# Setup of a gated cross-attention and expert block: table loads, small weights and POOL's first work in another order

**Profile.** The page is one execution under the profiler, slowest core; times in us unless marked ns, Lnnn a source line. Parts: engine busy times, 40 slices in busy tenths (PEclk is TensorE's granted clock), DMA queues, the critical chain, the costliest instruction groups (busy, mean ns, idle before and its releaser), DMA issues.

```text
span 518.9 us, 12517 instructions
## 1 busy us (share of the span) xinstructions
PE 457.2 (88%) x4795; PEld 374.1 (72%) x4795; DVE 411.9 (79%) x722; ACT 365.3 (70%) x649; POOL 272.3 (52%) x273
## 2 busy tenths in 40 slices
PE   3346779999999999999988787899999999999994
PEld 2225557788878888788877676688888888888882
DVE  1344788888898888988888765588889988988996
ACT  3325888888878888788877563667767777677772
POOL 3567788889889999899888654440000000000000
PEclk9996999999999999999999987999999999999997
DMA  4690000000000000000000000050200500320020
GB/s 99 223 303 9 17 17 16 3 16 18 17 17 4 16 18 18 3 2 4 1 3 3 1 3 1 3 162 1 103 2 0 184 0 0 94 88 0 0 81 21
DMA packets 24616, 20.38 MB, mean 39 GB/s; under 512 B 6923, under 2 KB 19014, under 8 KB 24566
## 3 DMA queue, kind: packets, MB, share of 16 engines
q1 hardware_dynamic: 23862, 19.35, 12.6%
q0 software_dynamic: 128, 0.20, 0.3%
q10 hardware_dynamic: 576, 0.13, 0.1%
HBM read 18.56 MB, written 1.11 MB: 38 GB/s over the span
## 4 chain that ended last, share of the span: by engine, by line
PE 53%; POOL 16%; ACT 14%; DVE 14%; issue 2%; DMA 1%; DVEq 0%; ACTq 0%; POOLq 0%
PE ps_q L981 7%; PE ps_q L982 7%; PE ps_q L983 7%; PE ps_t L1031 6%; POOL b_sh L456 5%; PE ps_y L1117 5%; DVE b_mx L781 4%; DVE b_sh L778 3%; DVE a_ss L773 3%; PE ps_t L982 3%; PE ps_t L983 3%; PE ps_s L982 3%; PE ps_s L983 3%; PE ps_t L981 3%; PE ps_s L981 3%
## 5 line engine op out<-in xcount | busy, mean ns | idle before, releaser
L732 DVE TENSOR_TENSOR hid_lo<-hid,hid_hi 128x512 fp32r<-128x512 f32 x128 | 87.9, 691 | 17.7 <-ACT hid_hi L534 15.4
L506 POOL TENSOR_TENSOR y_v<-y_mv,eps 128x4 f32<-128x4 f32 x3 | 0.6, 199 | 128.6 <-DVE y_mv L900 128.6
L543 ACT ACTIVATE hid<-ps_s,cols 128x512 f32<-128x512 f32 x62 | 42.7, 689 | 23.4 <-PE ps_s L983 21.1
L543 ACT ACTIVATE hid<-ps_t,cols 128x512 f32<-128x512 f32 x62 | 42.6, 689 | 20.6 <-PE ps_t L983 20.6
L981 PE MATMUL ps_q<-hid_hi,w_hi 128*128 128x512 f32 x128 | 50.8, 397 | 0.1
L982 PE MATMUL ps_q<-hid_lo,w_hi 128*128 128x512 f32 x128 | 50.7, 396 | 0.0
L983 PE MATMUL ps_q<-hid_hi,w_lo 128*128 128x512 f32 x128 | 50.4, 394 | 0.0
L456 POOL TENSOR_TENSOR b_sh<-b_sh,b_mx 128x1024 f32<-128x1024 f32 x16 | 30.5, 1905 | 26.3 <-DVE b_mx L781 26.3
L534 ACT CAST hid_hi<-hid 128x512 fp32r<-128x512 f32 x64 | 39.8, 621 | 5.6 <-PE ps_q L983 0.3
L1117 PE MATMUL ps_y<-wo_s,b_aT 128*128 128x128 f32 x256 | 33.5, 287 | 6.0 <-ACT b_aT L682 5.2
L1031 PE MATMUL ps_t<-cst,a_qk 128*128 128x128 f32 x256 | 34.3, 278 | 3.0 <-DVE a_qk L844 3.0
(11 more groups left out here) (205 smaller groups left out, 1410.0 us busy)
## 6 DMA issues: line engine op xcount, KB each, us to landing
gate_rows<-gates_dram SPq DMA_DIRECT2D x32, 256.0 KB, 4.8
w_whole<-in_L_ffn_w_dram SPq DMA_DIRECT2D x8, 512.0 KB, 7.1
x_in<-in_x_dram SPq DMA_DIRECT2D x16, 64.0 KB, 1.8
c_in<-in_ctx_dram SPq DMA_DIRECT2D x16, 64.0 KB, 1.9
m_in<-in_mask_BxSxS_if_dram SPq DMA_DIRECT2D x32, 32.0 KB, 2.1
out_dram<-y_all SPq DMA_DIRECT2D x3, 256.0 KB, 2.5
wqkv_whole<-in_L_ffn_Wq_dram SPq DMA_DIRECT2D x1, 512.0 KB, 3.9
wqkv_whole<-in_L_ffn_Wk_dram SPq DMA_DIRECT2D x1, 512.0 KB, 4.5
```

What stands on the lines that cost most here:

```text
L543: act.activation(hid[:, k % RING, :], hid_bank(g, k), ACT.Gelu_apprx_tanh, bias=cols[:, ROW_B1 + k:ROW_B1 + k + 1]).then_inc(hid_done, 1)
L732: dve.tensor_tensor(hid_lo[:, k % RING, :], hid[:, k % RING, :], hid_hi[:, k % RING, :].bitcast(F32), ALU.subtract).then_inc(lo_done, 1)
```

**Starting point.**

| | before |
|---|---|
| median of 3 runs | 520.14 us |
| profiled execution, its own time | 520.72 us |
| its span in the trace | 518.9 us |
| busy share PE / DVE / ACT / POOL | 88% / 79% / 70% / 52% |
| PE busy in 0-60 us, by stretches of 5 us | 0.00, 1.53, 3.45, 4.19, 0.00, 1.17, 4.51, 0.04, 4.22, 3.04, 3.49, 3.53 us |
| PE busy in 90-150 us | 57.94 of 60 us |
| granted PE clock, 35-50 us | 0.68, 0.64, 0.71 |

**Computes.**

```python
def _L0_xattn_ref(query_tokens, key_or_value_tokens, mask, Wq, bq, Wk, bk, Wv, bv, Wo, bo):
    ...  # 16 heads of 8: einsum projections, scores / sqrt(8), mask, softmax, Wo
def _L0_ffn_ref(x, ln_g, ln_b, Wq, Wk, Wv, q_scale, k_scale, Wo, gate_w, gate_b, w1, b1, w2, b2):
    h = layernorm(x, ln_g, ln_b)
    ...  # q, k, v = h @ Wq, Wk, Wv (16 heads of 64), q and k l2-normed and scaled
    logits = jnp.einsum('bhid,bhjd->bhij', q, k) * QK_SCALE
    ...  # causal softmax, times v, @ Wo
    h = layernorm(out, ln_g, ln_b)
    gate = jax.nn.softmax(h @ gate_w + gate_b, axis=-1)
    hid = jax.nn.gelu(jnp.einsum('bsd,edf->bsef', h, w1) + b1)
    exp_out = jnp.einsum('bsef,efd->bsed', hid, w2) + b2
    moe = jnp.einsum('bse,bsed->bsd', gate, exp_out)
    return layernorm(moe, ln_g, ln_b)
x = x + jnp.tanh(g_xattn[0]) * _L0_xattn_ref(_layernorm(x, axis=-1), ctx_1024, mask, ...)
x = x + jnp.tanh(g_ffn[0]) * _L0_ffn_ref(_layernorm(x, axis=-1), ...)
```

**Modification.** ACT loads the exponential table first; tanh, with its table and the return to the exponential one, moves from before the first tile to step 3. The cross-attention's key and value weights are issued by SP behind the query weight instead of by ACT. POOL makes the first two residuals at step 4 behind the first subtraction of maxima, the third behind the normalisation of tile 3, and the low part of the key weight (slice 1) stands ahead of that normalisation.

```diff
@@ sync
-            sp.dma_start(xw[:, 0, :], xwq).then_inc(xw_in, 16)
+            for j, w in enumerate((xwq, xwk, xwv)):
+                sp.dma_start(xw[:, j, :], w).then_inc(xw_in, 16)
@@ gpsimd, body(t), has(t, 4): after x_sh -= x_mx
                 if t == 4:
+                    pool.wait_ge(bias_made, 2)
+                    keep_x(0)
+                    keep_x(1)
                     low(wqkv_lo, wqkv, wqkv_hi, slice(0, 1), wqkv_high, 1, wqkv_low)
...
-                if t == 3:
-                    pool.wait_ge(bias_made, 2)
-                    keep_x(0)
...
-                if has(t, 2) and t > 2:
+                if t == 4:
+                    low(wqkv_lo, wqkv, wqkv_hi, slice(1, 2), wqkv_high, 2, wqkv_low)
+                if has(t, 2) and t > 4:
                     keep_x(t - 2)
                 if has(t, 1):
                     done(pool, "x_rstd", n[1])
                     pool.tensor_scalar(x_n[:, :], x_in[:, (t - 1) % INB, :], x_mv[:, 0:1], x_ln[:, 1:2], ALU.subtract,
                                       ALU.mult).then_inc(s["x_normed"], 1)
+                if t == 4:
+                    keep_x(2)
...
-                if t == 4:
-                    low(wqkv_lo, wqkv, wqkv_hi, slice(1, 2), wqkv_high, 2, wqkv_low)
@@ scalar
-            act.dma_start(xw[:, 1, :], xwk).then_inc(xw_in, 16)
-            act.dma_start(xw[:, 2, :], xwv).then_inc(xw_in, 16)
+            act.preload_act_table_set("natural_log_exp_and_others")
             act.wait_ge(setup_dve, 5)
...
-                if t == 0:
-                    act.wait_ge(tanh_in, 32)
-                    act.activation(tanh_g[:, :], gates_in[:, :], ACT.Tanh).then_inc(tanh_made, 1)
-                    act.preload_act_table_set("natural_log_exp_and_others")
...
                 if t == 3:
+                    act.wait_ge(tanh_in, 32)
+                    act.activation(tanh_g[:, :], gates_in[:, :], ACT.Tanh).then_inc(tanh_made, 1)
+                    act.preload_act_table_set("natural_log_exp_and_others")
                     high(wqkv_hi, wqkv, slice(0, 1), wqkv_in[0], wqkv_high)
                     high(wqkv_hi, wqkv, slice(1, 2), wqkv_in[1], wqkv_high)
```

**Outcome.** New time over old: 0.9917, so faster.

With the change the kernel took 515.9 us (median of 6 runs, 513.85 to 517.54) where it took 520.03 us before (519.87 to 520.49): a ratio of 0.9917, 95% interval 0.9900 to 0.9933. The profiled execution took 513.85 us, the fastest of the six, and its span is 512.0 us against 518.9 us. So the trace shows more gain (6.9 us) than the median (4.1 us), and both sizes have to be explained.

A forecast was written before the change was run, and what follows sets the result against it. The prediction took the fill to be bound by a chain through all engines, with POOL's fixed order putting setup first; gains of 1.9 + 2.6 = 4.5 us, minus 0.1 for friction, gave 515.7 us, range 514.2 to 518.0.

The forecast's parts named there:

- The fill, the first 60 us: First 60 us: a chain through all engines, with POOL's fixed order, bounds the fill; whatever it gets shorter comes off the end.
- The table loads taken from the first tile's path: ACT before the first tile: removing the tanh table load at 4.56 us and its return is worth little.
- the first maxima come 0.5 us later: First tile: small vectors, delayed almost 1 us on SP, make the maxima end near 19.9 us instead of 19.35 us.
- The first subtraction follows the maxima at once: POOL, first tile: without residuals and a normalisation ahead, the subtraction comes 2.9 us earlier than 22.83 us.
- Two residuals of 0.45 us behind it: POOL behind the first subtraction: with both residuals there, first inverse-sum pass and first residual stream come 1.9 us earlier.
- The key's low part and a normalisation fit into POOL's wait: POOL, tile 0: 2.31 us and 0.78 us go into a 4.41 us wait, so a_n starts 2.6 us earlier.
- The sum, 4.5 us less 0.1: Whole kernel: 1.9 + 2.6 = 4.5 us is carried to the end, minus 0.1 for friction.
- The strongest way to the other side: Fill: tanh stop, two table loads and later small vectors delay the first exponential; 521.5 us; chance of slower 0.06.

**Why the prediction was right.**

The forecast was 515.7 us (514.2 to 518.0); measured were 515.9 us. The main cause of the gain is POOL's order in the fill of the pipeline: with only POOL's program changed the kernel took 515.02 us, with only ACT's and SP's programs changed 520.09 us, against 520.38 us before in the same comparison. POOL's first subtraction of maxima no longer stands behind residuals and a normalisation (22.80 us before, 19.60 us after), and `a_n` of tile 0, the normalisation of its rows between the two attentions, no longer behind the low part of the key's weight (39.11 and 34.83 us).

1. *The fill, the first 60 us, is bound by POOL's order, and what it loses comes off the end.* Right. From tile 2's residual stream (`x_all`, the rows behind the first attention) to tile 15's passed 214.5 us before (68.27 to 282.80) and 214.5 us after (62.65 to 277.15), and between 214.5 and 214.6 us in each of four more kernels (POOL's order alone, ACT's and SP's parts alone, the whole change with the key's low part put back, and the whole change with filler matmuls on PE); from the first result of an expert (`y_T`) to the end 178.7 us before and 178.6 us after. Nothing of a later start was made up in these two stretches. The step between them, from tile 15 to the experts, was not as steady (point 6): with ACT's and SP's parts alone tile 15 came 0.87 us later than before and the first `y_T` 0.10 us earlier.

2. *The table loads taken from the first tile's path are worth little, and the first maxima come 0.5 us later.* Right in direction; the delay was 0.17 us (19.35 to 19.52 us). The first normalisation moved from 8.01 to 4.77 us, but PE turned its rows only 0.80 us earlier, since it turned weights until 8.10 us and needed the mask's DMA, and then stood 0.77 us for the small vectors that SP had issued 0.91 us later.

3. *The first subtraction follows the maxima at once, 2.9 us earlier.* Right: it moved from 22.80 to 19.60 us, 3.2 us, because the maxima were less late than put.

4. *Two residuals of 0.45 us behind it leave 1.9 us for the second pass of the softmax (times the inverse sum) and the first residual stream.* Near, with two errors that nearly cancel; by its own terms the forecast's sum is 2.9 - 0.9 = 2.0 us. The second pass came 1.66 us earlier, the stream 1.81 us. The subtraction gained 0.3 us more than put and the residuals took 0.87 us, but POOL also waited 0.68 us for `tg_bo` (the output bias times tanh of the gate), which the forecast did not have: 3.20 - 0.68 - 0.87 = 1.65 us. On DVE `tg_b`, another such product, stands ahead of `tg_bo`. It was 0.28 us long before and now took 1.96 us, from 19.62 to 21.58 us, while POOL's subtraction ran from 19.60 to 21.50 us. With POOL's order alone it took 1.96 us too, and with ACT's and SP's parts alone, where POOL stood idle then, 0.28 us.

5. *The key's low part and a normalisation fit into POOL's wait, so that `a_n` comes another 2.6 us earlier.* Right: `a_n` moved from 39.11 to 34.83 us, 4.28 us, of which 1.81 us came with the stream and 2.47 us in this step. With the low part alone put back behind the third residual, `a_n` began at 36.73 us and the kernel took 517.40 us.

6. *The sum, 4.5 us less 0.1, reaches the end.* Right in the medians: the sum at `a_n` is 4.28 us and the medians differ by 4.1 us. That these agree to 0.2 us is in part luck, since the six executions spread over 3.7 us and the 95% interval of the ratio leaves a gain between 3.5 and 5.2 us. The profiled execution gained 6.9 us, and the other 2.6 us are no work that the change took away. They lie in two places where PE's clock differed between the traced executions.

   In the first place, from tile 0's `a_n` to tile 1's stream passed 13.41 us before and 12.07 us in that execution, but 13.60, 13.56, 13.55 and 13.41 us in those four kernels. In the chains of waits PE's transposes of tile 1 and the scores behind them took 2.15 us there (1.09 + 1.06), against 3.61 us before (1.97 + 1.64) and 3.78 us with POOL's order alone (1.89 + 1.89). Where they lie, the granted clock was 0.84 in 40 to 45 us and 1.00 in 45 to 50 us after, 0.71 in 45 to 50 us before, and 0.77 in 45 to 50 us with POOL's order alone.

   In the second, the step from the last tile to the experts (tile 15's stream to the first `y_T`), passed 57.43 us before, 56.23 us after, and 56.26, 56.46, 56.35 and 57.94 us in the four. Between 295 and 335 us the granted clock, in stretches of 5 us, fell to 0.63 to 0.73 in three stretches in each of the two long ones (before, and with the filler matmuls). In the four short ones it fell to 0.66 in one stretch or to 0.80 to 0.86 in two. ACT's and SP's parts alone, which gained nothing, are among the short ones: this part goes with the clock of the traced execution and not with the change. The rows, granted clock behind the five engines' busy times, then the DMA share and GB/s; first three stretches of the kernel before, then three of the kernel after:

```profile
300.00:305.00 5.00, 5.00 (x88) 4.88 (x84) 4.53 (x7) 4.22 (x7) 2.66 (x3) 0.69 0.00 0
315.00:320.00 5.00, 2.61 (x12) 2.64 (x13) 3.03 (x5) 2.24 (x3) 2.42 (x2) 0.67 0.00 0
320.00:325.00 5.00, 4.39 (x24) 3.82 (x22) 0.89 (x3) 2.37 (x5) 0.82 (x4) 0.65 0.00 0
...
300.00:305.00 5.00, 3.91 (x84) 3.13 (x83) 1.26 (x3) 2.94 (x7) 2.21 (x2) 1.00 0.01 3
310.00:315.00 5.00, 3.27 (x17) 3.31 (x18) 2.37 (x3) 1.58 (x2) 2.32 (x2) 0.66 0.00 0
315.00:320.00 5.00, 3.73 (x81) 2.94 (x80) 1.14 (x4) 4.10 (x7) 0.49 (x2) 1.00 0.00 0
```

The forecast left the clock out, and the median, within its interval, does not speak against that. Which part of the extra gain the slower executions lacked is not shown: only one execution of each kernel was traced. But the mean granted clock is on record for each: with the whole change it was 0.974 in the executions of 513.85 and 514.59 us, 0.971 in those of 515.77 and 516.03 us, and 0.965 in that of 517.54 us. The sixth, 516.46 us, has 0.987 and does not fit. With POOL's order alone it was 0.974 at 513.73 and 513.87 us, 0.965 at 517.54 us, and again 0.987 at 516.16 us. This last one was traced, and there the column reads 1.00 for the first 40 us, in which the transposes of tile 0 took 1.97 us; so its mean is too high. In these two kernels the spread thus goes with the clock, but no experiment shows that the clock makes it, and why the clock differs from one execution to the next stays open. Filler matmuls that held tile 0's transposes at 1.04 us instead of 1.97 us did not lower the median (516.20 us); they ended with tile 1's transposes at 1.97 us.

The strongest way to the other side, that the stop for tanh and its table loads, moved to step 3, holds up the first exponential, did not come. ACT had the casts behind it, but was done at 21.01 us and then waited 0.53 us for POOL's subtraction; the first exponential began at 21.53 us, where it began at 24.73 us before. ACT's timeline after, 18 to 56 us:

```profile
17.45 1.28 ACT L633 ACT_TABLE_LOAD   x1
18.75 1.99 ACT L527 CAST wqkv_hi<-wqkv_whole 128x1024 fp32r<-128x1024 f32 x2
20.65 0.36 ACT L554 ACTIVATE xq_T<-ps_x,bqk 128x128 f32<-128x128 f32 x1
21.53 1.06 ACT L571 ACTIVATE x_sh<-x_sh 128x1024 f32<-128x1024 f32 x1 [0.53 <-POOL x_sh L406]
```

**What to carry to other kernels.**

In the fill of a pipeline, follow the chain through the engine whose fixed order stands between tiles, and look for setup work there that nobody needs yet: moving it into that engine's own wait gave all of this gain, while taking 2.8 us of ACT's table loads and tanh out of the first tile gave none, since DMAs, one of them issued later than before, were the next to wait for. Look also at what the moved work waits for: here tg_b, which POOL first reads at 259.88 us, stood ahead of tg_bo on DVE and put 0.68 us into the chain; the other order of the two was not tried. Sum a change only up to the first point where all engines go at the rate of the steady tiles; from there to the last tile the difference was carried to about 0.1 us. Where single executions spread by more than a term is worth, as here, compare starts in the trace and medians, and don't read the profiled execution's own gain as the change's.

**What the runs showed of the hardware that was not expected.**

- A small DVE instruction beside a POOL instruction can take as long as that one: tg_b (128x128, from and to SBUF, one scalar per partition) took 1.96 us while POOL subtracted 128x1024, in all four kernels where the two met, and 0.28 us in the two where POOL was idle. tg_g, which had started 0.17 us ahead of POOL, kept its 0.28 us. The Trainium skill says in "SBUF — State Buffer", section "Who interferes with whom", that DVE in a two-port mode and GpSimd share a pair of ports, and that whoever comes first keeps the pair for its whole instruction. The trace agrees: tg_b began 0.02 us behind POOL's subtraction and ended 0.08 us behind it. Which mode tg_b ran in, no trace here shows.
- A switch of ACT's table cost its load and no more: the load took 1.28 us from 15.94 us on, and tanh began at 17.23 us. The Trainium skill gives in "ScalarE: Activation LUTs", section "What ACT_TABLE_LOAD costs", about 1283 ns for the load, which the trace bears out, and some 1380 ns of drain with each switch, which no trace here shows.
- The column of the granted clock reads 1.00 for the first stretches of a trace even where the matmuls are long: the 8 transposes of tile 0 took 1.97 us under 1.00 before the change and 1.97 us under 0.50 after it, against 1.09 us in tile 1 after the rise. With POOL's order alone the column reads 1.00 up to 40 us, and the same transposes took 1.97 us there too. Before the first change that these traces show, the lengths tell the level (here 1.2 GHz), not the column.
